# Attention's weighted sums: a fixed first slot for each third of a group, fewer slot numbers loaded by TensorE, one wait for the clearing copies, and one-hots spread two groups ahead

### Which function is being tuned?

```python
ex = jnp.exp(attn - mx[src])
denom = jax.ops.segment_sum(ex, src, num_segments=n)
attn = ex / denom[src]
out_e = attn[:, :, None] * (v + ev)
agg = jax.ops.segment_sum(out_e, src, num_segments=n)
```

### What does the change do?

The first tile of each third goes to slot 0 at a fixed address, with `start=True`, so that it overwrites the slot; the other five tiles of a group keep a loaded slot and accumulate. `slot_row` holds five numbers for each group where it held eight. `wipe` clears slots 1 and up only (two, two and one, where it cleared three, three and two). TensorE waits once for all three copies of `wipe`, and no longer for the one-hots: GpSimd waits for these before `weigh`. The float32 one-hots have four buffers where they had two, and ScalarE spreads those of group g+2, where it spread those of group g+1.

```diff
-    hot8, hot = s.sb("hot8", [P, L, G, P], U8), s.sb("hot", [P, 2, G, P])
+    hot8, hot = s.sb("hot8", [P, L, G, P], U8), s.sb("hot", [P, L, G, P])
     none = s.sb("none", [P, 3, W])
-    firsts, slot_row = s.sb("firsts", [1, NG2, Q], I32), s.sb("slot_row", [1, NG2, G], I32)
+    moving = [j for o, n in parts for j in range(o + 1, o + n)]
+    firsts, slot_row = s.sb("firsts", [1, NG2, Q], I32), s.sb("slot_row", [1, NG2, len(moving)], I32)
@@ gpsimd, weigh
                 pool.wait_ge(ex_ready, g + 3)
                 pool.sem_inc(tick, 1)
+                pool.wait_ge(spread, g + 1)
+                pool.sem_inc(tick, 1)
@@ scalar
             def one_hots(g, q, loads):
 
                 act.wait_ge(hot_landed[q], loads * 16)
-                act.wait_ge(summed, Q * g + Q)
+                act.wait_ge(summed, Q * g)
                 act.sem_inc(tick, 1)
-                nc.scalar.copy(hot[:, q % 2].rearrange("p j n -> p (j n)"), hot8[:, q].rearrange("p j n -> p (j n)")).then_inc(spread, 1)
+                nc.scalar.copy(hot[:, q].rearrange("p j n -> p (j n)"), hot8[:, q].rearrange("p j n -> p (j n)")).then_inc(spread, 1)
 
             def wipe(h, c):
 
                 n = parts[c][1]
-                nc.scalar.copy(p_sum[:, h, c, 0:n], none[:, 0:n]).then_inc(wiped, 1)
+                nc.scalar.copy(p_sum[:, h, c, 1:n], none[:, 1:n]).then_inc(wiped, 1)
 
             def group(g, q, loads, left):
 
                 if left > 1:
                     weights(g + 2, (q + 2) % L)
+                    one_hots(g + 2, (q + 2) % L, loads)
                 if left:
-                    one_hots(g + 1, (q + 1) % L, loads)
                     for c in range(Q):
                         act.wait_ge(added, Q * g + c + 3)
                         wipe(q % 2, c)
@@ tensor, products
                 pe.wait_ge(wv_ready, g + 1)
                 pe.sem_inc(tick, 1)
-                pe.wait_ge(spread, g + 1)
+                pe.wait_ge(wiped, Q * g + Q)
                 pe.sem_inc(tick, 1)
                 for c, (o, n) in enumerate(parts):
-                    pe.wait_ge(wiped, Q * g + c + 1)
-                    pe.sem_inc(tick, 1)
                     for j in range(o, o + n):
-                        mm = nc.tensor.matmul(p_sum[:, h, c, bass.ds(slot[j], 1), :].rearrange("p a f -> p (a f)"), hot[:, h, j, :], wv[:, q, j, :],
-                                              start=False, stop=False, skip_group_check=True)
+                        to = p_sum[:, h, c, bass.ds(slot[moving.index(j)], 1), :].rearrange("p a f -> p (a f)") if j > o else p_sum[:, h, c, 0, :]
+                        mm = nc.tensor.matmul(to, hot[:, q, j, :], wv[:, q, j, :],
+                                              start=(j == o), stop=False, skip_group_check=True)
                     mm.then_inc(summed, 1)
```

More of the change, by code:

```diff
@@ L1951, in _ @@
             weights(0, 0)
+            one_hots(0, 0, 1)
             weights(1, 1)
-            one_hots(0, 0, 1)
+            one_hots(1, 1, 1)
             full = (NG2 - 2) // L
@@ L1956, in _ @@
                 for q in range(L):
-                    group(i * L + q, q, i + 1 + (q + 1) // L, 2)
+                    group(i * L + q, q, i + 1 + (q + 2) // L, 2)
             for g in range(full * L, NG2):
-                group(g, g % L, (g + 1) // L + 1, NG2 - 1 - g)
+                group(g, g % L, (g + 2) // L + 1, NG2 - 1 - g)
         @block.vector
@@ L1969, in _ @@
             for c, (o, n) in enumerate(parts):
-                nc.vector.tensor_tensor(out=slot_row[:, :, o:o + n], in0=blocks_of[:, :, o:o + n], in1=firsts[:, :, c:c + 1].broadcast_to([1, NG2, n]),
+                k = moving.index(o + 1)
+                nc.vector.tensor_tensor(out=slot_row[:, :, k:k + n - 1], in0=blocks_of[:, :, o + 1:o + n], in1=firsts[:, :, c:c + 1].broadcast_to([1, NG2, n - 1]),
                                         op=ALU.subtract).then_inc(slots_ready, 1)
```

### What did one profiled run look like?

The page is one execution under the profiler, slowest core; times in us unless marked ns, Lnnn a source line. Parts: engine busy times, 40 slices in busy tenths (PEclk is TensorE's granted clock), DMA queues, the critical chain, the costliest instruction groups (busy, mean ns, idle before and its releaser), DMA issues. The chain is left out here.

```text
span 6045.4 us, 103159 instructions
## 1 busy us (share of the span) xinstructions
PE 3497.4 (58%) x21281; PEld 2674.7 (44%) x21282; DVE 3568.2 (59%) x8518; ACT 1911.0 (32%) x4442; POOL 3799.9 (63%) x3879
## 2 busy tenths in 40 slices
PE   7858888888698333333353444444236645565556
PEld 5646666666575233333342222222136533444334
DVE  9858888888698433333354555555564454444444
ACT  7725555555344100000022222222147721111112
POOL 0047777777673577777716777777335537777774
PEclk9959999999898555555665555555579977667878
DMA  3069999999563211212218999999757622222221
GB/s 92 3 171 281 278 283 276 280 282 277 166 155 90 59 52 52 52 52 52 52 47 271 292 287 292 289 289 289 157 143 204 179 70 58 58 58 58 58 58 53
DMA packets 937029, 939.39 MB, mean 155 GB/s; under 512 B 330232, under 2 KB 777930, under 8 KB 936842
## 3 DMA queue, kind: packets, MB, share of 16 engines
q1 hardware_dynamic: 770906, 549.05, 33.6%
q0 software_dynamic: 137776, 369.86, 19.1%
q10 hardware_dynamic: 28288, 19.84, 1.1%
HBM read 686.22 MB, written 252.06 MB: 155 GB/s over the span
## 5 line engine op out<-in xcount | busy, mean ns | idle before, releaser
L1595 POOL DMA_INDIRECT edges_kv<-kv,edges_idx x880 | 839.2, 954 | 409.7 <-issue 268.0
L963 POOL DMA_INDIRECT by_src<-edges_rows,edges_pos x832 | 901.2, 1083 | 266.0 <-issue 259.9
L2225 POOL DMA_INDIRECT sum_rows<-table,sum_idx x832 | 806.6, 969 | 348.5 <-issue 253.4
L1322 POOL DMA_INDIRECT sum_rows<-table,sum_idx x832 | 790.1, 950 | 363.8 <-issue 251.2
L1399 PE MATMUL sum_p_sum<-sum_hot,sum_rows 128*128 128x128 f32 x1664 | 387.8, 427 | 665.7 <-DMA sum_rows<-table,sum_idx 665.7
L1399 PEld LDWEIGHTS sum_p_sum<-sum_hot,sum_rows 128*128 128x128 f32 x1664 | 360.0, 328 | 693.6 <-issue 693.6
L2323 PE MATMUL sum_p_sum<-sum_hot,sum_msg 128*128 128x128 f32 x1664 | 368.4, 412 | 473.5 <-DVE a_acc L2284 467.4
L1694 DVE TENSOR_TENSOR edges_kv<-edges_kv,edges_p_e 128x512 f32<-128x512 f32 x440 | 282.8, 684 | 532.1 <-DMA edges_kv<-kv,edges_idx 514.9
L2323 PEld LDWEIGHTS sum_p_sum<-sum_hot,sum_msg 128*128 128x128 f32 x1664 | 342.9, 314 | 558.5 <-issue 558.5
L1378 DVE TENSOR_TENSOR a_acc<-a_acc,sum_p_sum 128x128 f32 x832 | 235.6, 283 | 549.3 <-PE sum_p_sum L1399 548.2
L735 PE MATMUL edges_p_attr<-k_wekv,edges_attr 128*128 128x256 f32 x1664 | 476.4, 436 | 107.7 <-ACT edges_rows L810 105.9
(11 more groups left out here) (380 smaller groups left out, 8063.9 us busy)
## 6 DMA issues: line engine op xcount, KB each, us to landing
edges_ekv<-by_src SPq DMA_DIRECT2D x110, 1024.0 KB
v<-edges_kv SPq DMA_DIRECT2D x110, 512.0 KB, 4.1
sum_vv<-v SPq DMA_DIRECT2D x110, 512.0 KB, 3.9
edges_attr<-in_attr128T SPq DMA_DIRECT2D x104, 512.0 KB
edges_near<-h_in SPq DMA_DIRECT2D x832, 48.0 KB
sum_rows<-by_src SPq DMA_DIRECT2D x110, 264.0 KB, 3.0
edges_src_b<-rel SPq DMA_DIRECT2D x110, 256.0 KB
edges_dst_b<-dst SPq DMA_DIRECT2D x104, 256.0 KB
```

The costliest lines, as they stand in the source:

```text
L963: nc.gpsimd.indirect_dma_start(Dr.by_src0, bass.IndirectOffsetOnAxis(pos[:, q, j:j + 1], 0), rows[:, q % 2, j, :], None).then_inc(scattere ...
L1322: nc.gpsimd.indirect_dma_start(rows[:, q, j, :], None, Dr.table, bass.IndirectOffsetOnAxis(idx[:, q, j:j + 1], 0)).then_inc(fetched[q], 16)
L1595: nc.gpsimd.indirect_dma_start(kv[:, q, j, :], None, Dr.kv, bass.IndirectOffsetOnAxis(idx[:, q, j:j + 1], 0)).then_inc(fetched[q], 16)
L2225: nc.gpsimd.indirect_dma_start(rows[:, q, j, :], None, Dr.table, bass.IndirectOffsetOnAxis(idx[:, q, j:j + 1], 0)).then_inc(fetched[q], 16)
```

### How long did it take before?

| | |
|---|---|
| median of 3 runs | 6041.05 us (6038.72 to 6041.3) |
| the profiled execution, its own time | 6046.61 us |
| its span | 6045.4 us |
| products, start of the first to start of the last | 4457.9 to 4830.1 us |
| granted TensorE clock, 4550 to 4750 us | 1.00 of full speed |
| busy share of the DMA engines, 4550 to 4750 us | 0.71 |

### Faster or slower?

Change in run time: -0.21%.

The changed kernel took 6025.06 us (median of 9 runs, 6022.39 to 6035.45) against 6038.86 us for the kernel before (9 runs beside them): a ratio of 0.9979, 95% interval 0.9970 to 0.9989. That is 13.8 us faster, where 43 us were forecast, and at the upper edge of the range given.

The account below looks back on a forecast made before the run. TensorE's own instruction stream was taken to bound the products stage. Its gap shrinks by 0.36 us, with a little for the rest 0.40 us a group, over 110 groups 44 us: 5998 us, range 5970 to 6026.

Parts of the forecast that it names:

- nothing else would hold the stage above about 2.8 us per group: Products stage after the change: ScalarE's 2.7 us and GpSimd's 1.9 us of work a group were counted as less than the period.
- TensorE's own instruction stream sets the pace: Products stage, 3.38 us a group: the 0.95 us gap before the products read as TensorE's slot loads, waits and increments.
- The row that named a clearing copy as releaser of the gap: TensorE's 0.95 us gap: profile row disbelieved, since the copy this group needs belongs to two groups earlier and is long done.
- the 0.95 us before a group's products: TensorE's gap between groups: eight slot loads and three wait-and-increment pairs, to shrink by three eighths, 0.36 us.
- 0.04 us a group for all that is not the gap: TensorE's stream of matmuls: two pairs and three 55 ns register operations leave it, little added as most should hide behind matmuls.
- the prediction's 0.40 us a group: TensorE's whole forecast saving in the products stage, 44 us over 110 groups.
- The one-hots: TensorE's wait for them goes; said not to be on its path now, but to leave room for the shorter period.
- GpSimd's later start: GpSimd's product starts 1.05 us later behind the one-hots, but has more than a group of slack.
- the rival that it would add 28 us: If TensorE's gap waits for weighted values, GpSimd's 1.05 us delay enters a quarter of the groups: 6069 us; chance of slower 0.05.

### Why was the prediction wrong?

The prediction had the direction and missed the size: 43 us faster forecast, 13.8 us measured (0.9979, interval 0.9970 to 0.9989).

- **The main cause, and the step that failed: a second engine was almost as slow as the first.** The prediction said that after the change nothing else would hold the stage above about 2.8 us per group. It had counted the work of ScalarE and GpSimd and left out VectorE. VectorE was at 3.27 us a group by its own stream: 2.08 us of three adds and the pauses between them, and 1.04 or 1.34 us in which it loads three block numbers (0.745 us) and gets to the next add. The kernel before ran a group in 3.40 us on average, so 0.13 us a group, 14 us in all, could be had by anything that leaves VectorE alone. The stage lost 14.8 us (372.2 to 357.4 us, first product to last).
- **Shown on both sides.** With VectorE loading the block numbers of two groups at once, the changed kernel's ratio fell from 0.9979 to 0.9908 (stage 357.4 to 315.1 us), while the same edit in the kernel before gave 1.0004 (stage 372.2 to 371.0 us). The change moved the limit from TensorE to VectorE. The fixed first slot alone, with VectorE as it was, gave 0.9981, as much as the whole change. TensorE had other waits after the change, for GpSimd's product and for landing loads, but the lighter VectorE took 42 us off the stage without touching either.
- **"TensorE's own instruction stream sets the pace" was right**, for the kernel before. With rows of slot numbers misaligned there, the load grew by 1.01 us a group on average and the kernel by 110 us, 111 us being 110 times that. The row that named a clearing copy as releaser of the gap was rightly not believed: from 4500 to 4800 us TensorE's sequencer paused for 0.29 us where its loop turns and for no more than 0.15 us elsewhere.
- **The size of the gap's parts was wrong.** The prediction took the 0.95 us before a group's products as eight loads and three waits and took three eighths of it off, 0.36 us. It is one load instruction of 0.59 us for all eight numbers, which starts at about the last product of the group before, and then the waits, with 0.72 to 0.81 us from the load's end to the products. Five numbers instead of eight saved nothing on the load; worse, rows of five numbers are 20 bytes apart, and three loads of four then took 1.23 us instead of 0.59.
- **But that slower load did not cost the gain.** With the rows padded to eight numbers the load fell back to 0.59 us and the ratio was 0.9981 against 0.9979. It was hidden behind VectorE's 3.27 us. Only with the lighter VectorE did the padding show, 6.9 us in the stage's length of one trace each.
- **What was taken out of the stream of matmuls was underrated.** The prediction priced a register operation at the 55 ns that it lasts and let most of it hide behind the matmuls: 0.04 us a group for all that is not the gap. In the trace the next instruction starts 0.13 us after such an operation, and a wait with its increment takes 0.24 us. With the lighter VectorE as base, the fixed first slot alone gave 0.9927 (45 us), the one wait for the clearing copies alone 0.9935 (39 us). What stands within the stream delays what the sequencer issues behind it, the next load included: without two of the three waits the load started 0.3 to 0.5 us earlier, counted from the first product of the group before it, and here the load was on the path. So the prediction's 0.40 us a group was too little for TensorE and, with VectorE in the way, still three times too much for the kernel.
- **The one-hots** were called off TensorE's path, and that held but for the wait instruction itself: spreading them two groups ahead and taking the wait from TensorE gave 0.9969 (18.5 us) on the same base. GpSimd's later start did no harm that can be seen, as forecast; the rival that it would add 28 us did not come about.

### What carries over to other kernels?

Before pricing what a change frees on the limiting engine, work out the period of every other engine of the loop from its timeline, with its register loads and loop turns and not from its busy time: VectorE was only some 47% busy in the kernel before and yet 0.13 us a group from being the limit. Price what a sequencer issues by the spacing of its instructions and not by their duration. Where an engine reads indices at run time, load those of several passes in one instruction, and keep the rows aligned; and when a change gives less than it should, try the same small relief of a second engine on both kernels, since it works only where that engine is the limit.

### What did the runs show of the hardware?

- A load of numbers from SBUF into registers is one instruction. Five and eight aligned numbers cost the same here, sixteen more: eight 32-bit numbers took 592 ns on TensorE's queue, five 588 ns, sixteen 1.10 us (on VectorE's queue too). The Trainium skill, "DMA: Bandwidth & Descriptors", section "Latency and other measured facts", gives about 600 ns as the floor of a `tensor_load`. These rows agree.
- On TensorE's queue its cost depended on where the numbers begin. Five numbers in rows of 20 bytes took 0.59 us in every fourth group and 1.23 us in the others, eight in rows of 36 bytes 0.59 and 1.94 us in the same pattern. In both, every fourth row begins at a multiple of 16 bytes from the first; whether 16 bytes is the bound, or what is done in the longer time, was not tested further. VectorE's three numbers in rows of 12 bytes took 745 ns throughout, its eight in rows of four (a group has three) 597 ns; why the three take longer than the eight no run shows.
- Instructions of the sequencer, which the profile does not count as busy, cost real time. In the kernel before TensorE's stream had a register operation every 0.13 us, each 0.055 us long, and a wait with its increment took 0.24 us. Taking two of the three waits for the clearing copies out of TensorE's stream, with nothing else changed but the lighter VectorE, shortened the group from 3.40 to 2.98 us.
- A wait for a transfer can stay out of the rows of idle time: with VectorE loading for four groups at once, TensorE's sequencer stood still for a landing in 63 of 94 groups, mostly while the matmuls that it had issued before were still running. The pause shows in the gap between the sequencer's own instructions.
